# Pair-weighted averaging with gated output, 512 rows: TensorE's rows written out without a loop, v handed over by pairs of rows, LayerNorm sums in halves

## The diff under test

TensorE's steps from -10 to 513 are written out, with constants in all its waits; the other engines keep their loops. v of a pair of rows is projected 7 and 6 steps ahead of the pair's first row (9 and 8 before). The average waits in even steps for the v of its own pair, where it waited in every eighth step for the v of its 8 rows; ScalarE waits once a pair, not once in 8 rows, before it overwrites `vh`. The waits for the transposed x move with the shorter lead. VectorE's two LayerNorm sums of a group of 8 rows are each made in two halves in neighbouring steps.

```diff
--- before.py
+++ after.py
@@ -45,6 +45,8 @@
 PERIOD = 2 * R
 FIRST = 16
 LEAD_X = 10
+V_ODD = 7
+V_EVEN = 6
 AFTER = 2
 
 
@@ -260,11 +262,11 @@
             if ends:
                 body(QT_LOOPS - 1, False, True)
 
-        def steps(eng, step, prefetch=False):
+        def steps(eng, step):
 
             for c in range(-LEAD_X, FIRST):
                 step(0, c)
-            with nc.Fori(0, LOOPS, engines=[eng.engine], hint_back_edge=prefetch) as it:
+            with eng.Fori(0, LOOPS) as it:
                 for c in range(FIRST, FIRST + PERIOD):
                     step(it, c)
             for c in range(FIRST, FIRST + S + AFTER - TAIL):
@@ -617,8 +619,8 @@
 
                 def v_hi(q, i):
                     wait(act, v_pe, it, 24, 3 * q + i + 1)
-                    if i == 0 and q % 4 == 0:
-                        wait(act, o_pe, it, PERIOD, 2 * q - R)
+                    if i == 0:
+                        wait(act, o_pe, it, PERIOD, 2 * q - 2 * R + 2)
                     u = 6 * (q % 4) + 2 * i
                     act.activation(vh[:, q // 4 % 2, u:u + 2, :].rearrange("p u n -> p (u n)"), ps_vx[i % 2][:, :],
                                    ACT.Copy).then_inc(vh_sb, 1)
@@ -634,13 +636,13 @@
                     store_hi(m)
                 gate_of(0)
                 if c % 2:
-                    if exists(it, c, 9):
-                        v_hi((c + 9) // 2, 0)
-                elif exists(it, c, 8):
-                    v_hi((c + 8) // 2, 2)
+                    if exists(it, c, V_ODD):
+                        v_hi((c + V_ODD) // 2, 0)
+                elif exists(it, c, V_EVEN):
+                    v_hi((c + V_EVEN) // 2, 2)
                 gate_of(1)
-                if c % 2 and exists(it, c, 9):
-                    v_hi((c + 9) // 2, 1)
+                if c % 2 and exists(it, c, V_ODD):
+                    v_hi((c + V_ODD) // 2, 1)
                 if exists(it, c, 0):
                     wait(act, gated_sb, it, PERIOD, c + 1)
                     wait(act, p_pe, it, PERIOD, c - 3)
@@ -825,11 +827,15 @@
 
                 passes(dve, t, measure)
 
-            def mean_of(m):
-                dve.tensor_reduce(ln_sum[:, :], xa[:, m % 2, :, :], axis=AX_X, op=ALU.add).then_inc(ln_summed, 1)
-
-            def variance_of(m):
-                dve.tensor_reduce(ln_ssq[:, :], sq, axis=AX_X, op=ALU.add).then_inc(ln_ssummed, 1)
+            HALF = R * T // 2
+
+            def mean_of(m, half):
+                rows = slice(half * HALF, half * HALF + HALF)
+                dve.tensor_reduce(ln_sum[:, rows], xa[:, m % 2, rows, :], axis=AX_X, op=ALU.add).then_inc(ln_summed, 1)
+
+            def variance_of(half):
+                rows = slice(half * HALF, half * HALF + HALF)
+                dve.tensor_reduce(ln_ssq[:, rows], sq[:, rows, :], axis=AX_X, op=ALU.add).then_inc(ln_ssummed, 1)
 
             def mean_out():
                 dve.tensor_scalar(ln_mean[:, :], ln_sum[:, :], 1.0 / C, None, ALU.mult).then_inc(ln_mean_ok, 1)
@@ -840,8 +846,9 @@
 
 
             dve.wait_ge(ln_scaled, 1)
-            mean_of(0)
-            dve.wait_ge(ln_summed, 1)
+            mean_of(0, 0)
+            mean_of(0, 1)
+            dve.wait_ge(ln_summed, 2)
             mean_out()
             dve.wait_ge(zrs_ready, NB - ITER + BEFORE_X)
             zlast = slice(N - (ITER - BEFORE_X) * ZB, N)
@@ -853,7 +860,8 @@
             biased(T - 1, 0)
             dve.wait_ge(ln_squared, 1)
             variance_of(0)
-            dve.wait_ge(ln_ssummed, 1)
+            variance_of(1)
+            dve.wait_ge(ln_ssummed, 2)
             variance_out()
             biased(T - 1, 1)
             normalised(T - 1, 0)
@@ -872,29 +880,35 @@
                                       vh[at].rearrange("p u n -> p (u n)"), op=ALU.subtract).then_inc(vl_sb, 1)
 
                 if c % 2:
-                    if exists(it, c, 9):
-                        v_lo((c + 9) // 2, 0)
-                elif exists(it, c, 8):
-                    v_lo((c + 8) // 2, 2)
+                    if exists(it, c, V_ODD):
+                        v_lo((c + V_ODD) // 2, 0)
+                elif exists(it, c, V_EVEN):
+                    v_lo((c + V_EVEN) // 2, 2)
                 if exists(it, c, 0):
                     wait(dve, o_pe, it, PERIOD, c + 1)
                     wait(dve, g_sb, it, 2 * PERIOD, 2 * c + 2)
                     dve.scalar_tensor_tensor(ps_o[c % 2], ps_o[c % 2], 1.0 / W_SCALE, gate[:, c % 2, :, :],
                                              ALU.mult, ALU.mult).then_inc(gated_sb, 1)
+                m = ln_group(it, c, {1: -8, 2: -2}, 20)
+                if m:
+                    wait(dve, ln_scaled, it, 2, m + 1)
+                    mean_of(m, 0)
                 m = ln_group(it, c, {1: -7, 2: -1}, 19)
                 if m:
-                    wait(dve, ln_scaled, it, 2, m + 1)
-                    mean_of(m)
-                    wait(dve, ln_summed, it, 2, m + 1)
+                    mean_of(m, 1)
+                    wait(dve, ln_summed, it, 4, 2 * m + 2)
                     mean_out()
                 m = ln_group(it, c, {1: -5, 2: 1}, 17)
                 if m:
                     wait(dve, ln_squared, it, 2, m + 1)
-                    variance_of(m)
-                    wait(dve, ln_ssummed, it, 2, m + 1)
+                    variance_of(0)
+                m = ln_group(it, c, {1: -4, 2: 2}, 16)
+                if m:
+                    variance_of(1)
+                    wait(dve, ln_ssummed, it, 4, 2 * m + 2)
                     variance_out()
-                if c % 2 and exists(it, c, 9):
-                    v_lo((c + 9) // 2, 1)
+                if c % 2 and exists(it, c, V_ODD):
+                    v_lo((c + V_ODD) // 2, 1)
                 if exists(it, c, 0):
                     wait(dve, ghi_sb, it, PERIOD, c + 1)
                     dve.tensor_tensor(gt[:, c % 4, 1, :, :], ps_o[c % 2], gt[:, c % 4, 0, :, :],
@@ -993,9 +1007,9 @@
                         return
                     if a == 0:
                         wait(pe, glo_sb, it, PERIOD, c - 1)
-                        if c % R == 0:
-                            wait(pe, vh_sb, it, 24, 12 * (c // R + 1))
-                            wait(pe, vl_sb, it, 24, 12 * (c // R + 1))
+                        if c % 2 == 0:
+                            wait(pe, vh_sb, it, 24, 3 * (c // 2) + 3)
+                            wait(pe, vl_sb, it, 24, 3 * (c // 2) + 3)
                     b, s = c // R % 2, c % R
                     for k in range(T):
                         for n, (v, w) in enumerate(((vh, wth), (vh, wtl), (vl, wth))):
@@ -1022,8 +1036,9 @@
                     last.then_inc(g_pe, 1)
 
                 def project(q, i):
-                    if i == 0:
-                        wait(pe, xt_sb, it, R, q + 1)
+                    if i < 2:
+                        known = not isinstance(it, int) or R * it + q + i < S // 2
+                        wait(pe, xt_sb, it, R, q + i + known)
                     if i != 1:
                         wait(pe, vl_sb, it, 24, 3 * q + i // 2)
                     for half in range(2):
@@ -1039,7 +1054,9 @@
                     m = q // 4
                     if q % 4 == 0:
                         wait(pe, xlo_done, it, 2, m + 1)
-                    wait(pe, vl_sb, it, 24, 3 * q - 1)
+                    if q == 1:
+                        pe.wait_ge(xt_sb, 1)
+                    wait(pe, vl_sb, it, 24, 3 * (q - 1) - 1)
                     for u in range(2 * T):
                         last = nc.tensor.transpose(ps_xt[:, u * P:(u + 1) * P],
                                                    xs[:, m % 2, 2 * (q % 4) + u // T, u % T, :], ident_h[:, :])
@@ -1064,15 +1081,15 @@
                     pe.wait_ge(wl_sb, 2 * T * T)
                 gate_of(0)
                 if c % 2:
-                    if exists(it, c, 9):
-                        project((c + 9) // 2, 0)
-                elif exists(it, c, 8):
-                    project((c + 8) // 2, 2)
+                    if exists(it, c, V_ODD):
+                        project((c + V_ODD) // 2, 0)
+                elif exists(it, c, V_EVEN):
+                    project((c + V_EVEN) // 2, 2)
                 average(1)
                 gate_of(1)
                 if c % 2:
-                    if exists(it, c, 9):
-                        project((c + 9) // 2, 1)
+                    if exists(it, c, V_ODD):
+                        project((c + V_ODD) // 2, 1)
                 else:
                     if exists(it, c, -2):
                         output(c - 2)
@@ -1081,7 +1098,8 @@
                         turn_x((c + LEAD_X) // 2)
 
             pe.wait_ge(xs_const, 4)
-            steps(pe, step, prefetch=True)
+            for c in range(-LEAD_X, S + AFTER):
+                step(0, c)
 
 
 _INS = ["x"] + ["L0_conv_" + n for n in ("z", "mask", "gamma_m", "beta_m", "gamma_z", "beta_z", "w_z", "b_z",
```

## The program it belongs to

```python
# x: (1, 512, 384, 64) float32; z: (1, 384, 384, 128); S = 512 rows, N = 384, H = 8 heads, C = 32
def _L0_conv_ref(m, z, mask, ...):
    zn = layer_norm(z, gamma_z, beta_z)
    logits = jnp.einsum('bqkz,zh->bhqk', zn, w_z) + b_z[None, :, None, None]
    logits = logits + (INF * (mask - 1.0))[:, None, :, :]
    w = jax.nn.softmax(logits, axis=-1)
    mn = layer_norm(m, gamma_m, beta_m)
    v = (mn @ w_v + b_v).reshape(B, S, N, H, C)
    o = jnp.einsum('bhqk,bskhc->bsqhc', w, v)
    g = jax.nn.sigmoid(mn @ w_g + b_g).reshape(B, S, N, H, C)
    return (o * g).reshape(B, S, N, H * C) @ w_o + b_o

x = x + _L0_conv_ref(_gn(x), ...)      # _gn: group norm over 32 groups of 2 channels
```

## Baseline

| | us |
|---|---|
| median of 3 runs | 3115.78 (3115.39 to 3116.51) |
| profiled execution, own time | 3119.7 |
| its span | 3117.9 |
| TensorE busy (PE) | 2912.0, 93% |
| VectorE busy (DVE) | 2216.5, 71% |
| ScalarE busy (ACT) | 1951.8, 63% |
| GpSimd busy (POOL) | 1733.1, 56% |

### Profiler output for the unedited kernel

How to read it: one execution, slowest core, us unless ns; L and a number is a source line. 1 busy time by engine, 2 the same in 40 slices (tenths; PEclk the granted TensorE clock), 3 DMA queues, 4 the chain that set the end, 5 groups by cost and what they waited for, 6 DMA issues and landing times.

```text
span 3117.9 us, 159680 instructions
## 1 busy us (share of the span) xinstructions
PE 2912.0 (93%) x70202; PEld 2101.6 (67%) x70202; DVE 2216.5 (71%) x3405; ACT 1951.8 (63%) x3192; POOL 1733.1 (56%) x624
## 2 busy tenths in 40 slices
PE   6787659999999999999999999999999999999999
PEld 4555436777777777777777777777777777777776
DVE  7999956666666666766676667676766676766665
ACT  4666555666666666666666666666666666666664
POOL 4767665555555555555555555555555555555530
PEclk9988869999999999999999999999999999999999
DMA  8988611222211112222121222221112222121111
GB/s 349 383 340 326 250 42 44 65 64 64 64 54 56 58 58 64 64 64 63 54 62 51 59 64 64 64 61 57 54 54 64 64 64 64 56 62 54 54 44 44
DMA packets 213606, 287.38 MB, mean 92 GB/s; under 512 B 5366, under 2 KB 202104, under 8 KB 202248
## 3 DMA queue, kind: packets, MB, share of 16 engines
q1 hardware_dynamic: 211776, 276.84, 26.1%
q0 software_dynamic: 192, 0.59, 0.1%
q10 hardware_dynamic: 1032, 0.21, 0.0%
HBM read 227.29 MB, written 50.33 MB: 89 GB/s over the span
## 4 chain that ended last, share of the span: by engine, by line
PE 78%; DVE 11%; issue 6%; ACT 2%; POOL 2%; ACTq 0%; DVEq 0%; DMA 0%; POOLq 0%
PE pair L1004 47%; PE pair L1034 11%; PE pair L1020 10%; DVE reg_o L795 4%; PE pair L1056 3%; PE pair L1058 2%; PE pair L1057 2%; PE pair L1044 2%; DVE reg_a L812 2%; DVE pair L882 1%; DVE reg_g L900 1%; DVE reg_v L871 1%; ACT reg_a L652 1%; ACT reg_v L623 1%; DVE reg_g L760 1%
## 5 line engine op out<-in xcount | busy, mean ns | idle before, releaser
L1004 PE MATMUL pair<-wth,reg_v 128*32 128x384 f16 x24576 | 1685.3, 327 | 25.5 <-ACT reg_v L623 17.9
L1004 PE MATMUL pair<-reg_w,reg_v 128*32 128x384 f16 x12288 | 1046.5, 327 | 0.0
L615 ACT ACTIVATE reg_g<-pair,wback 128x384 f32<-128x384 f32 x1024 | 594.3, 580 | 715.4 <-PE pair L1020 714.4
L871 DVE TENSOR_TENSOR reg_v<-pair,reg_v 128x512 f16<-128x512 f32 x768 | 529.4, 690 | 547.9 <-ACT reg_v L623 547.4
L1004 PEld LDWEIGHTS pair<-wth,reg_v 128*32 128x32 f16 x24576 | 679.7, 97 | 332.3 <-ACT reg_v L623 32.6
L900 DVE TENSOR_TENSOR reg_g<-pair,reg_g 128x768 f16<-128x768 f32 x512 | 488.7, 955 | 235.3 <-ACT reg_g L647 234.1
L882 DVE SCALAR_TENSOR_TENSOR pair<-pair,reg_g 128x768 f32<-128x768 f32 x512 | 493.1, 963 | 68.1 <-PE pair L1004 63.7
L647 ACT ACTIVATE reg_g<-pair 128x768 f16<-128x768 f32 x512 | 415.6, 812 | 174.4 <-DVE pair L882 141.0
L623 ACT ACTIVATE reg_v<-pair 128x512 f16<-128x512 f32 x768 | 454.8, 592 | 84.7 <-PE pair L1004 51.7
L491 POOL TENSOR_TENSOR reg_x<-reg_x 128x1512 f16<-128x1512 f32 x64 | 197.3, 3083 | 547.7 <-ACT reg_x L592 547.7
L486 POOL TENSOR_TENSOR ln_rstd<-ln_var,mhalf 128x24 f32<-128x24 f32 x64 | 268.6, 4197 | 320.1 <-DVE ln_var L838 320.1
(11 more groups left out here) (136 smaller groups left out, 4112.2 us busy)
## 6 DMA issues: line engine op xcount, KB each, us to landing
reg_v<-in_x SPq DMA_DIRECT2D x12, 4096.0 KB, 13.0
reg_x<-in_x SPq DMA_DIRECT2D x64, 768.0 KB, 4.8
reg_o<-in_x SPq DMA_DIRECT2D x64, 768.0 KB, 5.0
out<-reg_o SPq DMA_DIRECT2D x64, 768.0 KB, 4.8
reg_x<-in_L_conv_z SPq DMA_DIRECT2D x36, 1024.0 KB, 11.8
reg_z<-in_L_conv_z SPq DMA_DIRECT2D x36, 1024.0 KB, 12.3
mk<-in_L_conv_mask POOLq DMA_DIRECT2D x3, 192.0 KB, 2.8
reg_w<-in_L_conv_w_v ACTq DMA_DIRECT2D x1, 64.0 KB
```

The costliest lines, as they stand in the source:

```text
L615: act.activation(gate[:, s % 2, a, :], ps_g[:, 0:N], ACT.Sigmoid, scale=wback[:, 1:2]).then_inc(g_sb, 1)
L871: dve.tensor_tensor(vl[at].rearrange("p u n -> p (u n)"), ps_vx[i % 2][:, :], vh[at].rearrange("p u n -> p (u n)"), op=ALU.subtract).then_ ...
L1004: last = mm(ps_o[c % 2][32 * j:32 * j + 32, a, :], v[:, b, T * s + k, h * HC:(h + 1) * HC], w[:, k, h, :], start=k == 0 and n == 0, stop=k ...
```

## A guess before measuring

TensorE was taken to bound the row stage; removing its 28 jumps would save 42 us by waits or 67 us by rates, taken as 48 us with LayerNorm halves free, giving 3068 us, 8 times in 10 between 3050 and 3092.

## On the chip

Change in run time: -2.5%.

| | before | after |
|---|---|---|
| median, us | 3116.15 (3115.39 to 3117.17, 4 runs) | 3037.8 (3036.28 to 3038.19, 4 runs) |
| ratio, with its 95% interval | | 0.9747 (0.9732 to 0.9763) |
| span of the profiled execution, us | 3117.9 | 3035.9 |

The kernel became faster by 78.4 us, 2.5%.

What follows compares the result with a forecast made beforehand.

Steps and rivals of the forecast that it cites:

- TensorE bounds the row stage, and its idle time is what can go: Row stage, from about 500 us to the end: TensorE busy about 293 of every 300 us; only its idle time can go.
- a jump costs about 2 us, read from matmuls per 20 us: TensorE's loop jump: the 20 us with the first jump hold 476 matmuls, others shown 520 and 536, so about 2 us.
- the size of the loss per turn: TensorE's 16-row loop: three groups of waits, before L1034 and the average at L1004, total 1.5 us a turn.
- the estimate by rates: TensorE's steady loop against rows without a jump: 25.6 against 26.4 matmuls per us, 28 x 2.4 = 67 us saved.
- some of the gain comes back at other waits: TensorE after the change: some of ScalarE's delay should return on the gate or L900, so 48 us was taken.
- the wait before the average was laid in part to v that comes late: Before L1004: waits of 1.05 us on ScalarE's L623 or 0.7 us on VectorE's L871; v ready earlier would remove them.
- the halved sums cost nothing and were given no gain: VectorE's LayerNorm halves: two short instructions more a group on an engine 69% busy, no cost on the path.
- The rival: TensorE's straight-line rows: 0.57 us fetch gap every second row, 256 gaps add 146 us, giving 3220 us; slower overall 0.06.
- The copy named: ScalarE's L623, named as releaser of a 1.05 us TensorE wait before the average at L1004.

## Review

### Why the prediction was wrong in size

**The main cause.** The kernel became 78.4 us faster, because TensorE no longer waits for its own instructions at the loop's jump, nor for VectorE at each boundary of 8 rows. By the starts of the rows, each turn of 16 rows lost 1.90 us around the jump and 0.74 us at its rows 8 and 9, and after the change it loses nothing. That the jump is a loss is shown by four kernels. With TensorE's rows written out and nothing else the kernel took 3080.1 us for 3116.8. With the whole change but the loop kept it took 3107.5 us. With turns of 32 rows in place of 16 in the kernel before it took 3099.9 us, and with the loop left as it was but its jump not announced 3189.1 us. That it waits for instructions is shown by their packets: in all four kernels with a loop the jump ended 1.41 to 1.42 us after one 16 KB packet of instructions had landed, early or late. The other loss is a delay on VectorE that either of the other two parts removes alone once the rows are written out: 3033.7 us with the new handover and whole sums, 3042.0 us with the old handover and halved sums, for 3080.1 us with neither.

**The parts do not add up, since the two losses overlap.** Row 0 of a turn is such a boundary too, and there the jump covered VectorE's delay. With the jump alone taken out 36.8 us went, and 0.74 us a turn appeared at row 0. With the whole change but the loop kept only 9.3 us went; the jump cost 2.38 us a turn there.

**Right: TensorE bounds the row stage, and its idle time is what can go.** After, it is busy for 300.00 of 300 us at the full granted clock, and 16 rows take 80.54 us for 83.18.

**Right: a jump costs about 2 us, read from matmuls per 20 us.** By the starts of the rows it is 1.90 us around the jump.

**Wrong, and the step that failed: the size of the loss per turn.** The prediction added the waits at the jump to 1.5 us a turn, 28 x 1.5 = 42 us, and took 48 us. The loss was 2.65 us a turn, 28 x 2.65 = 74 us. Two things are missing in the 1.5 us. First, 0.42 us at the jump itself, where TensorE's idle time is counted from the modelled end of a pipelined matmul: the gap of 1.20 us between two groups (0.11 us undisturbed) was listed as 0.91, and that of 0.79 as 0.49. The Trainium skill, "Perfetto Trace Analysis", section "Tensor Engine Instruction (MATMUL, LD_WEIGHTS)", says that the profiler estimates this end from the instruction's size and a delay of SBUF. Its section "Identifying the Most-Contended Engine" calls matmul busy time a bad measure for how far a kernel is from its limit. This trace agrees: the busy time fell by 32.9 us with the same matmuls. Second, 0.74 us at rows 8 and 9, where TensorE's waits for VectorE's split of o (5.2 us from 1000 to 2800 us) and for ScalarE (3.4 us) were left out of the sum. They are listed as 0.39 us a turn. Outside the turns the sum had nothing for the loop's exit, where rows 480 and 481 lost 3.9 us, nor for the first row of the stage, which starts 4.0 us earlier. It starts at 443.7 to 444.3 us in the three kernels with the new handover, and at 446.2 to 449.3 us in the five without it.

**Too low as well: the estimate by rates, and luck where it comes near.** From matmuls per us, 25.6 in the loop and 26.4 in rows without a jump, the prediction had 67 us. A rate counts starts and so has none of the error above, but 26.4 is the mean of picked slices of 20 us. The whole stretch from 500 to 620 us has 3120 matmuls, 26.0 per us, since those rows also lose time at boundaries of 8 rows. That gives 1.4 us a turn or 40 us in all, near the 36.8 us of the jump alone. It is luck that 26.4 is also the rate after the change.

**Right for the jump alone and wrong for the whole change: some of the gain comes back at other waits.** With only the rows written out, TensorE's wait for VectorE's split of o stands 44 times from 1000 to 2800 us where it stood 22 times. In the whole change nothing came back: ScalarE and VectorE kept their loops, and in that stretch TensorE waits for neither.

**Wrong in the mechanism: the wait before the average was laid in part to v that comes late.** With only the rows written out and v handed over as before, that wait was gone; with the new handover and the loop kept it stayed, once a turn, under three different releasers or none. The copy named had been made for rows 8 ahead. It was merely the event that came last before TensorE started again.

**Right beside the new handover only: the halved sums cost nothing and were given no gain.** There the kernel took 3033.7 us without them and 3037.8 with them, a difference that the intervals (0.9717 to 0.975 and 0.9732 to 0.9763 of before) do not settle. Beside the old handover they bring 38 us (3080.1 to 3042.0).

**The rival did not occur.** It had the straight-line rows wait for a fetch at every second row, which gave 3220 us. Written out, TensorE's rows are fetched one packet of 16 KB every 4.8 us on the mean, and no row waits for one. The number of packets hardly changes, 547 for 583: the loop was fetched anew in each turn as well. The Trainium skill, "Runtime: NRT & Kernel Launch", section "Instruction fetch mechanics", says that fetching ahead is sequential and that a taken branch out of the window at hand has to wait for its page. This trace agrees, with 1.40 us for the jump that is taken and 0.09 us for the one that is not.

**Left open.** Why the packet started 0.85 us later against the jump when the loop was kept beside the other two parts (the two loop bodies differ in their instructions, and no kernel isolated this), and why the jump ends 1.4 us after the landing and not at it. The new handover and the halved sums were not run alone beside the old loop, and the earlier start of the stage was seen in one trace of each kernel only.

### What to carry to other kernels

Measure a loop's price by the starts of the same instruction from turn to turn and compare with turns or rows that have no jump. The list of idle time undercounted on TensorE (1.5 us listed at the jump, 1.90 lost), and its releaser was only the last event before the restart. On an engine that bounds the kernel, write the loop out, or make its turns longer and announce the jump, if its body is fetched anew in each turn. Two changes that shorten the same late chain are not to be added, and a large wait can cover a small one behind it: test each one alone.

### What the runs showed of the hardware

- A taken jump of TensorE's took 1.40 us in the mean with a hint in the kernel before (2.23 us in the whole change but the loop kept, where the packet started later) and 3.57 us without the hint. It ended 1.42 us after the landing of an instruction packet of 16384 bytes, which itself took 1.0 to 1.1 us. A jump that leaves the loop took 0.09 us.
- A second gap (0.79 us in the turn shown) ends 3.2 us behind the jump's end, in the middle of a group of matmuls, with no wait in the program there. In all 28 turns it ended 1.37 us (deviation 0.09) after the landing of the next instruction packet. In the kernel with the rows written out there is none.
- The exit of the loop is dearer with the hint: rows 480 and 481 lost 3.9 us in the kernel before and 1.5 us with the whole change but the loop kept, and without the hint only the 0.7 us of their boundary of 8 rows. In the kernel before, the gap there ended 1.55 us after the landing of a packet.
